# A three-stage decoder layer: first units behind each layer norm in two passes, and two decays moved by one slot

### What is the reference?

```python
x = x + mixer(layernorm(x), W_in, ...)          # x: 16 x 112 x 512
x = x + cross_attention(layernorm(x), ctx, Wq, Wk, Wv, Wo)
x = x + experts(layernorm(x), gate_w, w_gate, w_up, w_down, ...)

# mixer
zxbcdt = (h @ W_in + b_in) * mup_vector         # dt, B, C, x and z in one projection
xBC = silu(causal_conv(xBC) + conv_b)
dt = softplus(dt + dt_bias)
a = exp(dt * -exp(A_log))
states = associative_scan(combine, (a, db))
y = einsum(states, Ch) + D_param * x
y = group_rms_norm(y * silu(z)) * norm_w
return y @ W_out + b_out
```

### What was edited?

Six things change together.

- The first unit behind each norm (dt, q 0, gate 0) is computed in a high pass of eight products that needs only the high half of the activations, and then a low pass of four. The gate unit has the second sequence's logits between its passes.
- At the start, the low halves of the dt and first B/C units, and the high half of that B/C unit, move to VectorE. The dt unit's low half comes before the low halves of the activations. GpSimd waits for VectorE's two bias steps before its first weight.
- Filler products: 18 to 23 and 6 to 3 at the start, 6 to 3 in the third norm.
- The transposes of the first norm go to banks 2 and 3 and those of the second to banks 0 and 1, and the second norm's two waits for keys' and values' low halves go.
- VectorE normalises by (x - mean) * rstd, and the shift is made only for the sequence that ScalarE normalises.
- ScalarE makes the decays of units 0 and 1, which are those of group 0 for its two sequences, at the start of the slot of group 6 and not of group 7.

```diff
@@ -140,10 +140,10 @@
 
 
 SPLIT = split_slots()
-HI_ENGINE = {u: "act" for u in PARTED}
+HI_ENGINE = {u: "dve" if u == ("bc", 0) else "act" for u in PARTED}
 LO_ENGINE = {u: "pool" for u in PARTED}
 for _u in PARTED:
-    if _u[0] in ("x", "z"):
+    if _u[0] in ("x", "z", "dt") or _u == ("bc", 0):
         LO_ENGINE[_u] = "dve"
     if _u[0] == "down":
         LO_ENGINE[_u] = "dve"
@@ -191,6 +191,12 @@
     pe.matmul(out, w_hi, x_hi, start=start, stop=False)
     pe.matmul(out, w_hi, x_lo, start=False, stop=False)
     return pe.matmul(out, w_lo, x_hi, start=False, stop=stop)
+
+
+def matmul_high(pe, out, w_hi, w_lo, x_hi, start):
+
+    pe.matmul(out, w_hi, x_hi, start=start, stop=False)
+    pe.matmul(out, w_lo, x_hi, start=False, stop=False)
 
 
 def build(nc, d, out_dram):
@@ -437,7 +443,7 @@
             eng.wait_ge(drained, c + 1)
 
     def ln_bank(m):
-        return banks[((4, 5), (6, 7), (7, 6))[m // NB][m % NB]][:, 0:KD * T].rearrange("p (k t) -> p k t", k=KD)
+        return banks[((2, 3), (0, 1), (7, 6))[m // NB][m % NB]][:, 0:KD * T].rearrange("p (k t) -> p k t", k=KD)
 
     def tok(b):
         return slice(b * T, (b + 1) * T)
@@ -494,8 +500,10 @@
             return LN_FIRST
         if before == NB:
 
-            return LN_FIRST + (3 * (i + 1) if n == 3 else 3 * NB + 4 * (i + 1))
-        return LN_FIRST + 7 * (m - NB) + n
+            return LN_FIRST + (3 * (i + 1) if n == 3 else 3 * NB + 4)
+        if i == 0:
+            return LN_FIRST + 13 + n
+        return LN_FIRST + 13 + 7 + 3
 
 
     with ctx, late, nc.Block() as block:
@@ -551,10 +559,6 @@
             def turn_norm(m):
 
                 wait_normed(pe, m)
-                if m == NB:
-                    pe.wait_ge(v_lo_done, 3)
-                elif m == NB + 1:
-                    pe.wait_ge(k_lo_done, 3)
                 view = ln_bank(m)
                 for k in range(KD):
                     ins = pe.transpose(view[:, k, :], xn[:, m % NB, k * P:(k + 1) * P], ident[0:T, 0:T])
@@ -607,6 +611,23 @@
                                            hi(unit)[:, w], lo(unit)[:, w], k == 0, k == KC - 1)
                 ins.then_inc(v_done, 1)
 
+            def weight(unit, k):
+                w = slice(k * P, (k + 1) * P)
+                return hi(unit)[:, w], lo(unit)[:, w]
+
+            def fresh_high(unit, out, m):
+
+                wait_split(pe, unit)
+                pe.wait_ge(ln_hi, m + NB)
+                for k in range(KD):
+                    matmul_high(pe, out, *weight(unit, k), xt_hi[:, k, :], k == 0)
+
+            def fresh_low(unit, out, m):
+                pe.wait_ge(ln_lo, m + NB)
+                for k in range(KD):
+                    ins = pe.matmul(out, weight(unit, k)[0], xt_lo[:, k, :], start=False, stop=k == KD - 1)
+                return ins
+
             def project(c):
                 unit = CHUNKS[c]
                 wait_split(pe, unit)
@@ -620,15 +641,13 @@
 
 
             pe.wait_ge(zeros_made, 1)
-            keep_busy(18, banks[2])
+            keep_busy(23, banks[6])
             pe.wait_ge(ident_in, 16)
             turn_norm(1)
             turn_norm(0)
-            keep_busy(6, banks[2])
-            pe.wait_ge(ln_lo, NB)
-
-
-            project(0)
+            keep_busy(3, banks[6])
+            fresh_high(CHUNKS[0], proj_bank(0)[:, 0:TOK], 0)
+            fresh_low(CHUNKS[0], proj_bank(0)[:, 0:TOK], 0).then_inc(proj_done, 1)
             project(1)
             pe.wait_ge(drained, 1)
             for b in range(NB):
@@ -761,8 +780,9 @@
                                        k == 0, k == KD - 1)
                 ins.then_inc(q_done, 1)
 
-            pe.wait_ge(ln_lo, 2 * NB)
-            for head in range(4):
+            fresh_high(("q", 0), q_bank(0), NB)
+            fresh_low(("q", 0), q_bank(0), NB).then_inc(q_done, 1)
+            for head in range(1, 4):
                 queries(head)
 
             def scores(n):
@@ -870,13 +890,17 @@
 
             logits_of(0)
             turn_norm(2 * NB + 1)
-            keep_busy(6, banks[2])
+            keep_busy(3, banks[3])
+            fresh_high(("gate", 0), gu_bank(0)[:, 0:TOK], 2 * NB)
             logits_of(1)
+            fresh_low(("gate", 0), gu_bank(0)[:, 0:TOK], 2 * NB)
 
             def gate_up(c):
                 if c >= GU_BANKS:
                     pe.wait_ge(h_done, c - GU_BANKS + 1)
                 for o, kind in ((0, "gate"), (TOK, "up")):
+                    if c == 0 and kind == "gate":
+                        continue
                     if c == 0 and kind == "up":
                         turn_logits()
                     unit = (kind, c)
@@ -1032,7 +1056,7 @@
             v = 2
             for slot in [("bc", 1)] + [("in", g) for g in range(NG)]:
                 pending = len(units_of(slot, HI_ENGINE, "act"))
-                if slot == ("in", NG - 1):
+                if slot == ("in", NG - 2):
                     decays(0)
                     decays(1)
                 for j, c in enumerate(SLOT_CHUNKS[slot]):
@@ -1221,6 +1245,7 @@
             made_link(pool.tensor_tensor(base[:], tap_bias[:, :, 3], edge[:, :, 0], ALU.subtract))
             made_link(pool.tensor_tensor(base[:], base[:], par[:, :, CONVB_], ALU.add))
             assert made[0] == TAPS_STEPS
+            pool.wait_ge(const_dve, 2)
             split_lo("start")
             split_lo(("bc", 0))
 
@@ -1320,10 +1345,6 @@
         @block.vector
         def _(dve):
             def split(slot, first_=0, end=None):
-                for unit in units_of(slot, HI_ENGINE, "dve")[first_:end]:
-                    wait_loaded(dve, unit)
-                    wait_place(dve, unit)
-                    dve.tensor_copy(hi(unit), raw(unit)).then_inc(hi_done["dve"], 1)
                 for unit in units_of(slot, LO_ENGINE, "dve")[first_:end]:
                     wait_hi(dve, unit)
                     dve.tensor_tensor(lo(unit), raw(unit), hi(unit).bitcast(F32), ALU.subtract).then_inc(lo_done["dve"], 1)
@@ -1354,14 +1375,15 @@
                 ln_link(dve.tensor_tensor(ln_spare(m, 1), ln_spare(m, 0), ln_r[:, a], ALU.mult))
                 ln_link(dve.scalar_tensor_tensor(ln_spare(m, 2), ln_spare(m, 1), -0.5, ln_r[:, a], ALU.mult, ALU.mult))
                 ln_link(dve.scalar_tensor_tensor(ln_rstd[:, a], ln_spare(m, 2), 1.5, ln_r[:, a], ALU.add, ALU.mult))
-                ln_link(dve.scalar_tensor_tensor(ln_shift[:, a], ln_mv[:, m, 0:1], -1.0, ln_rstd[:, a], ALU.mult, ALU.mult))
+                if m % NB == 0:
+                    ln_link(dve.scalar_tensor_tensor(ln_shift[:, a], ln_mv[:, m, 0:1], -1.0, ln_rstd[:, a], ALU.mult, ALU.mult))
 
             def normed(m):
 
                 if m >= NB:
                     wait_turned(dve, m - NB)
-                dve.tensor_scalar(xn[:, m % NB, :], x[:, m % NB, :], ln_rstd[:, m:m + 1], ln_shift[:, m:m + 1],
-                                  ALU.mult, ALU.add).then_inc(ln_xn_dve, 1)
+                dve.tensor_scalar(xn[:, m % NB, :], x[:, m % NB, :], ln_mv[:, m, 0:1], ln_rstd[:, m:m + 1],
+                                  ALU.subtract, ALU.mult).then_inc(ln_xn_dve, 1)
 
             def norm_lo(m):
                 dve.wait_ge(ln_hi, NB - m if m < NB else m + 1)
@@ -1379,6 +1401,11 @@
                 dve.tensor_tensor(v_to(v_lo, p, b, chunks), v_bank(p, s)[0:SL, 0:len(chunks) * 2 * HD], v_to(v_hi, p, b, chunks).bitcast(F32),
                                   ALU.subtract).then_inc(v_lo_done, 1)
 
+
+            def high(unit):
+                wait_loaded(dve, unit)
+                wait_place(dve, unit)
+                dve.tensor_copy(hi(unit), raw(unit)).then_inc(hi_done["dve"], 1)
 
             for b in range(NB):
                 dve.wait_ge(x_in[b], 16)
@@ -1397,12 +1424,14 @@
             ln_link(dve.scalar_tensor_tensor(ln_shift[:, 0:NB], ln_mv[:, 0:NB, 0], -1.0, ln_rstd[:, 0:NB], ALU.mult, ALU.mult))
             assert ln_count[0] == LN_FIRST
             normed(1)
+            split("start", 0, 1)
+            high(("bc", 0))
             dve.wait_ge(par_in, 16)
             dve.tensor_tensor(bias[:], par[:, :, BIAS_], par[:, :, MUP_], ALU.mult).then_inc(const_dve, 1)
+            dve.wait_ge(const_dve, 1)
+            dve.tensor_tensor(bias[:, 0:1], bias[:, 0:1], par[:, 0, EXTRA_:EXTRA_ + 1], ALU.add).then_inc(const_dve, 1)
             norm_lo(1)
             norm_lo(0)
-            dve.wait_ge(const_dve, 1)
-            dve.tensor_tensor(bias[:, 0:1], bias[:, 0:1], par[:, 0, EXTRA_:EXTRA_ + 1], ALU.add).then_inc(const_dve, 1)
 
 
             def tap(v, k):
@@ -1431,7 +1460,7 @@
                     else:
                         tap(v + i, k)
 
-            split("start")
+            split("start", 1)
             dve.wait_ge(tok_in, 16)
             dve.tensor_scalar(a_log[:], a_log[:], MOST_LOG_A, None, ALU.min).then_inc(const_dve, 1)
             dve.wait_ge(u_out, 1)
```

### What did one profiled run look like?

One profiled execution on the slowest core, in us unless ns is written; L12 is line 12 of the kernel. 1 busy time (PEld: TensorE's weight loads), 2 busy tenths in 40 slices (PEclk: granted clock), 3 DMA queues, 4 the chain that ended last, 5 costly groups with the idle time before them and its releaser, 6 DMA issues.

```text
span 404.3 us, 7821 instructions; the slowest of 8 cores (397.8 to 404.3 us)
## 1 busy us (share of the span) xinstructions
PE 392.4 (97%) x2766; PEld 345.7 (85%) x2766; DVE 272.6 (67%) x669; ACT 236.0 (58%) x559; POOL 123.1 (30%) x134
## 2 busy tenths in 40 slices
PE   6999999799999999999999999999999999999996
PEld 5999999555545998899999998799999999999994
DVE  4799996677786754654454467659977687767642
ACT  3797875555554675865666676356555555555430
POOL 4580003057544075774656676100000000000000
PEclk9888999899999899999999999999999999999889
DMA  8985672020404624032222224024755655565201
GB/s 210 269 257 172 219 232 81 0 79 2 147 11 157 234 79 156 16 143 78 82 78 82 78 89 148 1 80 157 238 197 191 219 176 174 214 207 184 79 0 45
DMA packets 11941, 53.19 MB, mean 132 GB/s; under 512 B 2016, under 2 KB 2896, under 8 KB 11904
## 3 DMA queue, kind: packets, MB, share of 16 engines
q1 hardware_dynamic: 11488, 52.47, 40.3%
q10 hardware_dynamic: 416, 0.23, 0.2%
HBM read 52.24 MB, written 0.46 MB: 130 GB/s over the span
## 4 chain that ended last, share of the span: by engine, by line
PE 92%; DVE 3%; ACT 2%; DMA 1%; issue 1%; SPq 0%; ACTq 0%; DVEq 0%
PE bank L191 25%; PE bank L192 24%; PE bank L193 24%; PE bank L701 7%; PE bank L649 3%; PE bank L789 2%; PE bank L675 2%; DMA x<-in_x_dram 1%; PE bank L723 1%; PE bank L687 1%; PE bank L661 1%; PE bank L549 1%; PE bank L560 1%; DVE xn L1363 1%; ACT w_hi L930 1%
## 5 line engine op out<-in xcount | busy, mean ns | idle before, releaser
L191 PE MATMUL bank<-xt,w_hi 128*128 128x224 f32 x476 | 134.3, 282 | 1.0 <-DVE q_lo L1568 1.0
L192 PE MATMUL bank<-xt,w_hi 128*128 128x224 f32 x476 | 133.1, 280 | 0.0
L193 PE MATMUL bank<-xt,w_lo 128*128 128x224 f32 x476 | 132.8, 279 | 0.0
L930 ACT ACTIVATE w_hi<-w_raw 128x512 fp32r<-128x512 f32 x176 | 101.1, 623 | 1.0 <-DMA w_raw<-in_w_dram 0.9
L191 PEld LDWEIGHTS bank<-xt,w_hi 128*128 128x128 f32 x476 | 93.7, 197 | 4.6 <-issue 2.1
L192 PEld LDWEIGHTS bank<-xt,w_hi 128*128 128x128 f32 x476 | 93.7, 197 | 1.7 <-issue 0.2
L193 PEld LDWEIGHTS bank<-xt,w_lo 128*128 128x128 f32 x476 | 93.8, 197 | 0.0
L1202 POOL TENSOR_TENSOR w_lo<-w_raw,w_hi 128x512 fp32r<-128x512 f32 x55 | 70.4, 1297 | 53.9 <-ACT w_hi L930 53.8
L1329 DVE TENSOR_TENSOR w_lo<-w_raw,w_hi 128x512 fp32r<-128x512 f32 x121 | 78.7, 704 | 0.7 <-ACT w_hi L930 0.7
L1171 ACT ACTIVATE silu<-bank 128x224 f32<-128x224 f32 x33 | 11.8, 357 | 55.2 <-PE bank L193 55.2
L1703 DVE TENSOR_TENSOR scaled<-silu,scale 128x224 f32<-128x224 f32 (+3 forms) x41 | 15.9, 388 | 29.9 <-ACT silu L1171 29.8
(11 more groups left out here) (196 smaller groups left out, 745.2 us busy)
## 6 DMA issues: line engine op xcount, KB each, us to landing
w_raw<-in_w_dram SPq DMA_DIRECT2D x63, 768.0 KB, 4.5
w_raw<-in_w_dram SPq DMA_DIRECT2D x3, 256.0 KB, 6.6
c_raw<-in_ctx_t_dram SPq DMA_DIRECT2D x2, 376.0 KB, 6.7
x<-in_x_dram SPq DMA_DIRECT2D x2, 224.0 KB, 4.1
out_dram<-x SPq DMA_DIRECT2D x2, 224.0 KB, 2.5
b_out<-in_b_out_dram SPq DMA_DIRECT2D x1, 224.0 KB, 12.0
par<-in_par_dram ACTq DMA_DIRECT2D x1, 148.0 KB, 4.2
mask_raw<-in_mask_dram SPq DMA_DIRECT2D x1, 82.0 KB, 11.7
```

What stands on the lines that cost most here:

```text
L191: pe.matmul(out, w_hi, x_hi, start=start, stop=False)
L192: pe.matmul(out, w_hi, x_lo, start=False, stop=False)
L193: return pe.matmul(out, w_lo, x_hi, start=False, stop=stop)
L930: act.activation(hi(unit), raw(unit), ACT.Copy).then_inc(hi_done["act"], 1)
```

### What were the times without the change?

| | before |
|---|---|
| median of 3 runs | 405.27 us |
| the profiled execution's own time | 406.09 us |
| its span on the slowest core (core 3) | 404.3 us |
| spans of the 8 cores | 397.8 to 404.3 us |
| mean granted clock of the cores | 0.970 to 0.993 |
| TensorE (PE) busy | 392.4 us, 97% |
| VectorE (DVE) busy | 272.6 us, 67% |
| ScalarE (ACT) busy | 236.0 us, 58% |
| GpSimd (POOL) busy | 123.1 us, 30% |

### What did the forecast say?

TensorE, busy 97% of the span, sets the end; only its idle and lower-clock stretches can give time back. Gains of 2.4 (start), 3.5 (projections' end), 0 and 0.7 us (second, third norm) make 405.3 - 6.6 = 398.7; predicted 398.8, range 396.5 to 402.0 us.

### Faster or slower?

The kernel now needs 1.5% less time.

The changed kernel takes 398.84 us (median of 4 runs, 398.1 to 400.99) against 405.69 us for the kernel before in the same session (404.97 to 406.19). The ratio is 0.9853, with a 95% interval of 0.9815 to 0.9891: faster. On the chips of the experiments one die often ran at a lower granted clock whatever the kernel, so for them I also compare the spans of cores whose mean granted clock is above 0.98, over all runs of one chip.

The account below looks back on a forecast made before the run.

Parts of the forecast that it names:

- The end of the input projections: Where ScalarE's table loads and decays delay TensorE: moving them one slot earlier gains 3.5 us, from wait and slow clock.
- The clock term: Behind TensorE's 2.65 us wait as the input projections end: 1.3 us of slow clock gained.
- The wait itself: TensorE's 2.65 us wait as the input projections end: 2.2 us of it gained.
- The start: First norm to second projection: faster normalising, no wait for low halves, shorter idle; about 2.4 us in sum.
- The first term: At the kernel's start: with GpSimd quiet, VectorE normalises faster and the transposes come about 0.9 us earlier.
- The second: At the kernel's start: the first unit no longer waits for the low halves, about 0.8 us.
- The third: At the kernel's start: five more fillers shorten the idle, so some half clock after it may go, 0 to 1.5 us.
- The second norm: At the second norm: TensorE had no wait there, so nothing is gained.
- The third norm: At the third norm: high pass replaces excess fillers and second logits before gate weights; VectorE's chain loses a step; 0.7 us.
- The way to a slower kernel: Whole kernel: busier TensorE clocked lower (6 us), low halves late (2 us), ending at 407 us; chance of slower 0.02.

### Why was the prediction right in its sum and wrong in a term?

The forecast was 398.8 us (range 396.5 to 402.0) from a gain of 6.6 us off 405.3 us, which makes 398.7; 398.84 us was measured. The main cause of the gain is the move of the first two decays, with ScalarE's table loads around them, out of the last projection slot. With only that undone the whole-run time of the changed kernel could not be told from before (ratio 0.9982, interval 0.9956 to 1.0009), and its cores at a mean granted clock above 0.98 took 2.8 us more than those of the changed kernel with 18 fillers for 23 (396.4 against 393.6 us; before 397.9 us, all on one chip). With only that done, such cores of the kernel before took 3.0 us less on another chip (395.4 against 398.4 us). That the total came out to the tenth is luck: two terms fell short by 1.6 us together, and 2.2 us came from a stage that the forecast did not count.

- The end of the input projections was forecast at 3.5 us: 2.2 us of a 2.65 us wait and 1.3 us of half clock behind it. The slowest cores gained 2.8 us. The clock term held: filling the wait with products on zeros and changing nothing else brought the cores from about 22.3 to 20.9 us. The wait itself fell as forecast, from 2.65 to 0.49 us, but what it was worth was put too high: cores at full clock went from 20.9 to 19.4 us, 1.45 us. The forecast left out that two smaller waits would appear behind it, 0.19 us for the next mixing and 0.68 us for GpSimd's squares, where the full-clock cores of before had waited only 0.2 us.
- The start was forecast at 2.4 us and gave 1.5 us on the slowest cores. This is the step that failed, in what it counted and not in the direction. From VectorE's step for the first norm's variance to the end of the second unit the slowest core took 10.36 us before and 8.85 us after.
  - The first term, 0.9 us for a faster normalising, was right: VectorE's operation took 0.55 us on every core of the changed kernel, and 1.64 us, or began 1.1 us later, on five of eight cores before; with the weight work put back on GpSimd four of eight cores were held up so again.
  - The second, 0.8 us for not waiting for the low halves, measured 0.7 us at the end of the second unit (7.87 us with the first unit computed in one pass again, 7.18 us in two). On another chip, in profiles whose cores were at full clock over this stretch, it did not last: the first decay products came at 57.83 us in the median with one pass and at 57.80 us with two and 18 fillers, because a wait for the convolution near 32 us had been 0.6 us shorter.
  - The third, 0 to 1.5 us of half clock, was put down to the five fillers. The half clock did go, from three cores of before (the slowest among them) to none, but it stayed away with 18 fillers too and came back on two cores with the weight work on GpSimd and 23 fillers: a shorter wait, not the longer filler, took it away.
  - What the forecast left out is that ScalarE can be late for its own row: on the slowest core of the changed kernel it waited 2.29 us for the first weight's transfer, and the stretch took 8.85 us where it took 7.2 us on its quickest cores.
- The second norm was forecast to give nothing: 172.13 us before and 172.15 us after from the mixer's first output product to the third norm.
- The third norm was forecast at 0.7 us and gave 0.70 us. With one pass again 0.5 us of it went, in a wait of 0.61 us for the low halves. The other 0.2 us fit the step that left VectorE's chain: TensorE's wait for the normalised rows of the second sequence fell from 0.44 to 0.26 us, and to 0.25 us with one pass too.
- The change itself so explains 5.0 us between the slowest cores. The other 2.2 us lie in the expert stage, where the slowest core of before ran at a mean granted clock of 0.83 from 376 to 390 us, and that of after at 1.00. Nothing there was changed, and six of the eight cores of before took the same 138.5 to 138.7 us for this stage as the slowest core of after (138.57 us). Why cores 2 and 3 of before ran at the lower clock there stays open, and whether the other executions did is not known; the forecast knew of no such term. The interval of the ratio, 4.4 to 7.5 us, holds both 5.0 and 6.6 us. On the chip where the cores can be compared at full clock, the gain was 4.3 us (397.9 against 393.6 us with 18 fillers), of which the decays' move is 2.8 us, the weight work 0.6 us and the passes 0.5 us.
- The way to a slower kernel, lower clocks for a busier TensorE and late low halves, did not happen: the mean granted clock over the eight cores rose from 0.984 to 0.990, and on the slowest core TensorE waited for low halves in front of none of the three low passes. Stretches at 0.81 did not go, though: they were longer on die 0 before and on die 1 after.

### What carries over to other kernels?

Here a pair of switches of ScalarE's table, moved from just ahead of a change of stage to one slot earlier, where six banks gave slack, gave 3.0 us back: look for such loads on the chain of waits, and move the pair to a slot whose delay can be worked off. A gain at the start of a long buffered stage must be followed to the end of that stage; on one chip 0.6 us of it came back here as a wait for the convolution. In a metric of the slowest of eight cores, an idle stretch can be paid twice, once as a wait and once as the half clock behind it on whichever core draws it; where the wait can't be shortened, fillers can take the second payment away, as they did here (22.3 to 20.9 us with the wait's end unmoved). And a total that agrees says little for its terms: check each by its own stretch.

### What did the runs show of the hardware?

- Half clock behind an idle stretch is drawn per core. Behind the same 2.65 us wait eleven of sixteen cores (before, and the changed kernel with its decays put back) showed the granted clock of 0.5, which is 1.2 GHz, and five stayed at 2.4 GHz. At the start of the kernel before, cores that had idled 2.94, 2.96 and 3.62 us dropped and one that had idled 2.95 us did not; with the decays early in it one that had idled 3.11 us did not either. With the weight work put back in the changed kernel one dropped after 2.71 us and one after 1.12 and 0.68 us in two pieces. In the changed kernel, where the waits at the projections' end are 0.49, 0.19 and 0.68 us, none of eight dropped there.
- VectorE and GpSimd can hold each other up. VectorE's normalising of 112 x 512 from SBUF took 0.55 us alone; with GpSimd's subtraction of a weight (1.3 us) around it, it took up to 1.64 us or began about 1.1 us late, on five of eight cores before and on none of the 32 cores of the four profiled kernels in which GpSimd was kept quiet. The Trainium skill, "SBUF — State Buffer", section "Who interferes with whom", says that such an operation can take the port pair that the two share and that whoever issues first holds it for the whole instruction. The lengths in the trace agree: the added 1.1 us are most of GpSimd's 1.3 us, and they come either inside the operation or ahead of it. With the weight work put back one core shows the other order: VectorE's operation, begun at 8.14 us, took its 0.55 us, and GpSimd's, begun at 8.27 us, took 1.55 us. The recorded starts do not always show who was first: on the slowest core of before VectorE's is 0.03 us ahead of GpSimd's, and it was VectorE that took longer.
- There is a third clock state, of a whole die. In the profile of before, all four cores of die 0 showed a granted clock of 0.81 from about 24 to 36 us and from 132 to 144 us; cores 2 and 3 alone showed it from about 378 to 392 us too. After the change die 1 had it longer than die 0. The Trainium skill, "TensorE: Matmul & The Clock Gate", section "Seeing it yourself", tells of a peak-current limit that takes a whole die to 13/16 of the clock and holds it there while the load lasts. The 0.81 agrees with it. The rest does not in these traces: in the profiles of before and of the change each stretch ended within some 16 us with TensorE as busy as before (with one pass again, on another chip, one lasted from about 80 to 240 us), and two cores of a die had it without the other two. On the chip of four experiments the profiled cores whose mean clock was above 0.98 showed none of it while TensorE worked.
- A table load took 1.28 us, and the next function began at once: the load began at 60.87 us and the first exponential at 62.17 us.
